# Decoder of two layers on eight cores: norm epsilon on VectorE, one pass for the time-step product, and linear attention's evictions and feature maps moved between engines

**Trace summary.** How to read it: one execution, slowest core, us unless ns; L and a number is a source line. 1 busy time by engine, 2 the same in 40 slices (tenths; PEclk the granted TensorE clock), 3 DMA queues, 4 the chain that set the end, 5 groups by cost and what they waited for, 6 DMA issues and landing times.

```text
span 470.6 us, 6951 instructions; the slowest of 8 cores (465.7 to 470.6 us)
## 1 busy us (share of the span) xinstructions
PE 432.8 (92%) x2146; PEld 284.3 (60%) x2146; DVE 343.7 (73%) x483; ACT 235.4 (50%) x345; POOL 157.5 (33%) x150
## 2 busy tenths in 40 slices
PE   3899999999999999999999999998949957999995
PEld 2667798665654444744444444448738436999994
DVE  2735749898883886899999999986994685446443
ACT  3544454663473456779888885511403441353420
POOL 2042331433550123024565565676820143000001
PEclk9899999999999997999999999998979997999999
DMA  7800007331150021000036000000053004445301
GB/s 200 258 1 1 1 1 239 102 92 46 50 163 20 1 44 24 1 0 1 1 80 212 0 1 0 1 0 1 26 185 148 0 3 164 148 157 203 135 1 45
DMA packets 9940, 32.44 MB, mean 69 GB/s; under 512 B 1824, under 2 KB 2336, under 8 KB 8624
## 3 DMA queue, kind: packets, MB, share of 16 engines
q1 hardware_dynamic: 9904, 31.99, 21.2%
HBM read 31.46 MB, written 0.52 MB: 68 GB/s over the span
## 4 chain that ended last, share of the span: by engine, by line
PE 77%; DVE 10%; issue 4%; DMA 3%; ACT 2%; POOL 2%; SPq 1%; DVEq 0%; POOLq 0%; ACTq 0%
PE psum L1252 12%; PE psum L110 8%; PE psum L111 8%; PE psum L112 8%; PE psum L1268 8%; PE psum L591 4%; PE psum L1285 3%; DMA r_raw<-in_wqkv 3%; PE psum L478 3%; PE psum L1781 3%; PE psum L534 3%; PE psum L625 3%; PE psum L546 2%; DVE s_state L1476 2%; PE psum L630 2%
## 5 line engine op out<-in xcount | busy, mean ns | idle before, releaser
L1252 PE MATMUL psum<-f_xT,f_w 128*128 128x512 f32 (+2 forms) x208 | 79.0, 533 | 0.3 <-ACT f_xT L1343 0.3
L139 POOL TENSOR_TENSOR var_eps<-mean_var,ln_eps 128x1 f32<-128x1 f32 x20 | 9.0, 449 | 159.0 <-DVE mean_var L132 159.0
L1252 PEld LDWEIGHTS psum<-f_xT,f_w 128*128 128x128 f32 x208 | 36.1, 190 | 37.6 <-issue 37.1
L1616 POOL TENSOR_TENSOR s_decay<-s_decay,s_u 128x1024 f32<-128x1024 f32 x16 | 34.9, 2179 | 46.2 <-DVE s_state L1476 26.2
L1412 ACT ACTIVATE s_decay<-s_dt,s_a 128x512 f32<-128x512 f32 x60 | 38.3, 712 | 9.6 <-DVE s_state L1476 9.5
L1476 DVE TENSOR_TENSOR_SCAN s_state<-s_decay,s_state 128x1028 f32<-128x1028 f32 x16 | 40.2, 2512 | 1.0
L1268 PE MATMUL psum<-f_down,f_hT 128*128 128x512 f32 x88 | 39.6, 598 | 0.0
L110 PE MATMUL psum<-w_xl,w_hi 128*128 128x256 f32 x128 | 37.7, 295 | 0.8 <-DVE w_xl L2187 0.8
L112 PE MATMUL psum<-w_xh,w_hi 128*128 128x256 f32 x128 | 37.1, 290 | 0.0
L111 PE MATMUL psum<-w_xh,w_lo 128*128 128x256 f32 x128 | 37.1, 290 | 0.0
L1624 POOL TENSOR_TENSOR s_y<-s_y,s_state 128x1024 f32<-128x1024 f32 x16 | 35.2, 2199 | 4.8 <-DVE s_state L1486 3.8
(11 more groups left out here) (216 smaller groups left out, 1025.2 us busy)
## 6 DMA issues: line engine op xcount, KB each, us to landing
w_raw<-in_w_chunks SPq DMA_DIRECT2D x8, 1536.0 KB, 7.5
f_scales<-in_f_scales SPq DMA_DIRECT2D x17, 256.0 KB, 3.5
r_raw<-in_wqkv SPq DMA_DIRECT2D x3, 1024.0 KB, 11.4
l_raw<-in_l_w SPq DMA_DIRECT2D x4, 768.0 KB, 10.2
f_words<-in_f_words SPq DMA_DIRECT2D x4, 512.0 KB, 7.6
x<-in_x SPq DMA_DIRECT2D x4, 256.0 KB, 4.6
r_wo<-in_wout SPq DMA_DIRECT2D x1, 1024.0 KB, 9.1
l_wo<-in_l_wo SPq DMA_DIRECT2D x1, 1024.0 KB, 5.9
```

The lines of the kernel that those rows point to most:

```text
L1252: done = nc.tensor.matmul(plan.psum((what, t))[:, tokens], k.f_w[:, col:col + P], k.f_xT[:, c, tokens], start=c == 0, stop=c == NE - 1)
L1616: k.nc.gpsimd.tensor_tensor(before, before, k.s_u[:, :, 0:BEFORE], ALU.mult).then_inc(k.s_weighed_ok, 1)
```

**Starting point.**

| | before |
|---|---|
| time, median of 2 | 473.04 us (472.5 to 473.57) |
| profiled execution: its time / span of its slowest core | 472.09 us / 470.6 us |
| spans of the 8 cores | 465.7 to 470.6 us |
| mean granted TensorE clock | 0.971 to 0.979 |
| busy: PE, VectorE, ScalarE, GpSimd | 432.8 (92%), 343.7 (73%), 235.4 (50%), 157.5 (33%) us |
| chain that ended last | PE 77%, VectorE 10%, issue 4%, DMA 3%, ScalarE 2%, GpSimd 2% |

**Task.**

```python
# x [4, 512, 512] float32, ctx_1024 [4, 512, 256] float32; all weights float32 but L0's packed FP4 feed-forward
x = layernorm(x + L0_attn(x))           # causal softmax attention with rotary positions
x = layernorm(x + L0_xattn(x, ctx))     # mixing by a softmax over features
x = layernorm(x + L0_ffn(x))            # FP4 weights, silu(gate) * up, RMS norm
x = layernorm(x + L1_attn(x))           # linear attention:
#   q, k, v = x @ Wq.T + bq, x @ Wk.T + bk, x @ Wv.T + bv
#   context = (elu(q) + 1) * cumsum((elu(k) + 1) * v, axis=tokens) * 32 ** -0.5;  return context @ Wo.T + bo
x = layernorm(x + L1_xattn(ctx, x))     # selective scan over ctx, gated by silu(x):
#   u = silu(conv(ctx @ in_proj.T) + conv_b);  dt_low [16], B [16], C [16] = x_proj @ u
#   dt = softplus(dt_proj @ dt_low + dt_proj_b)         # rank 16 -> 512 channels
#   state = state * exp(dt * A) + dt * u * B;  y = state . C + D * u;  return y * silu(x)
x = layernorm(x + L1_ffn(x))            # 512 -> 2048 -> 512, silu(gate) * up
# layernorm(x) = (x - mean) / sqrt(var + 1e-5), without scale or bias
```

**Patch.** Five things are done at once. (1) In the norms of layers 3, 4, 5 and in the last norm tile of every layer, VectorE adds epsilon behind bn_aggr. (2) The time step's product has its 16 rows stacked three times (weights high, low, high against rows high, high, low) as 48 float32r rows: one pass instead of a float32 product's; VectorE splits the weights during the first attention and subtracts the low rows of the projection. (3) In linear attention ScalarE makes relu(-x), relu(x) and exp(-relu(-x)) of q and k, and also evicts v with its bias for the first three blocks; GpSimd adds the two parts of a feature map; VectorE keeps v's product, the running sum and the context. GpSimd's bias additions are spread between its other work. (4) The thirds of the last feed-forward's first low weights come behind linear attention's products, ahead of its norms, no longer in the gate stage. (5) The last feed-forward's input is turned and split by token tile, no longer by pairs of features. New buffers (l_v, s_w_dt_hi, s_w_dt_raw, s_w_dt_r, s_pick, l_neg_bias) and semaphores are left out below.

```diff
@@ -125,20 +125,36 @@
     dve.wait_ge(k.norm_done[i % 2], norm_count(layer, i) + 1)
 
 
+def eps_on_vector(layer, i):
+    return layer > 2 or i == NT - 1
+
+
 def norm_moments(k, dve, layer, i, source=None):
     nc, s = k.nc, i % 2
     nc.vector.bn_stats(k.moments[:, s, :], k.summed[:, s, :] if source is None else source)
     nc.vector.drain()
-    nc.vector.bn_aggr(k.mean_var[:, s, :], k.moments[:, s, :]).then_inc(k.norm_var[s], 1)
+    if not eps_on_vector(layer, i):
+        nc.vector.bn_aggr(k.mean_var[:, s, :], k.moments[:, s, :]).then_inc(k.norm_var[s], 1)
+        return
+    nc.vector.bn_aggr(k.mean_var[:, s, :], k.moments[:, s, :])
+    nc.vector.drain()
+    nc.vector.tensor_scalar(k.var_eps[:, s:s + 1], k.mean_var[:, s, 1:2], LN_EPS, None, ALU.add).then_inc(k.norm_var[s], 1)
+
+
+def norm_eps_count(layer, i):
+
+    tiles = [(at, j) for at, tiles in enumerate((NT, NT, NT)) for j in range(tiles)]
+    return sum(not eps_on_vector(at, j) for at, j in tiles if j % 2 == i % 2 and (at, j) <= (layer, i))
 
 
 def norm_rstd(k, pool, layer, i):
 
     nc, s, n = k.nc, i % 2, norm_count(layer, i) + 1
     pool.wait_ge(k.norm_var[s], n)
-    nc.gpsimd.tensor_tensor(k.var_eps[:, s:s + 1], k.mean_var[:, s, 1:2], k.ln_eps[:, 0:1],
-                            ALU.add).then_inc(k.norm_eps[s], 1)
-    pool.wait_ge(k.norm_eps[s], n)
+    if not eps_on_vector(layer, i):
+        nc.gpsimd.tensor_tensor(k.var_eps[:, s:s + 1], k.mean_var[:, s, 1:2], k.ln_eps[:, 0:1],
+                                ALU.add).then_inc(k.norm_eps[s], 1)
+        pool.wait_ge(k.norm_eps[s], norm_eps_count(layer, i))
     nc.gpsimd.tensor_tensor(k.rstd[:, s:s + 1], k.var_eps[:, s:s + 1], k.minus_half[:, 0:1],
                             ALU.pow).then_inc(k.norm_rstd[s], 1)
...
@@ -931,6 +947,7 @@
         if n in BITS_AT:
             bits(k, dve, *BITS_AT[n])
         if n == INPUT_AT:
+            split_time_weights(k, dve)
...
@@ -1190,7 +1213,21 @@
     sp.dma_start(k.s_w_in[:], d["s_w_in"]).then_inc(k.s_w_in_in, 16)
     sp.dma_start(k.s_ctx[:], d["s_ctx"]).then_inc(k.s_ctx_in, 16)
     sp.dma_start(k.s_w_proj[:], d["s_w_proj"]).then_inc(k.s_w_proj_in, 16)
-    sp.dma_start(k.s_w_dt[DT_ROW:DT_ROW + DT_RANK, :], d["s_w_dt"]).then_inc(k.s_w_dt_in, 16)
+    sp.dma_start(k.s_w_dt[DT_ROW:DT_END, :], d["s_w_dt"]).then_inc(k.s_w_dt_in, 16)
+    sp.dma_start(k.s_pick[DT_ROW:DT_END, :], d["s_pick"]).then_inc(k.s_w_dt_in, 16)
+
+
+def split_time_weights(k, dve):
+
+    nc, rows = k.nc, slice(DT_ROW, DT_END)
+    dve.wait_ge(k.s_w_dt_in, 32)
+    nc.vector.tensor_copy(k.s_w_dt_hi[rows, :], k.s_w_dt[rows, :]).then_inc(k.s_w_dt_hi_ok, 1)
+    nc.vector.tensor_scalar(k.s_w_dt_raw[rows, :], k.s_w_dt[rows, :], k.s_pick[rows, 1:2], None,
+                            ALU.mult).then_inc(k.s_w_dt_raw_ok, 1)
+    dve.wait_ge(k.s_w_dt_hi_ok, 1)
+    dve.wait_ge(k.s_w_dt_raw_ok, 1)
+    nc.vector.scalar_tensor_tensor(k.s_w_dt_r[rows, :], k.s_w_dt_hi[rows, :].bitcast(F32), k.s_pick[rows, 0:1],
+                                   k.s_w_dt_raw[rows, :], ALU.mult, ALU.add).then_inc(k.s_w_dt_ok, 1)
 
...
@@ -1291,17 +1328,17 @@
...
-            done = nc.tensor.matmul(plan.psum("proj")[0:DT_ROW + DT_RANK, :], k.s_w_proj[:, t, :], k.s_u[:, t, :],
+            done = nc.tensor.matmul(plan.psum("proj")[0:DT_END, :], k.s_w_proj[:, t, :], k.s_u[:, t, :],
                                     start=t == 0, stop=t == NE - 1)
         plan.filled(done, "proj")
 
     def time_steps():
-        pe.wait_ge(k.s_w_dt_in, 16)
-        pe.wait_ge(k.s_low_ok, 1)
-        rows = slice(DT_ROW, DT_ROW + DT_RANK)
+        pe.wait_ge(k.s_w_dt_ok, 1)
+        pe.wait_ge(k.s_dt_split_ok, 1)
+        rows = slice(DT_ROW, DT_END)
         for t in range(NE):
             plan.wait_free(pe, ("dt", t))
-            plan.filled(nc.tensor.matmul(plan.psum(("dt", t)), k.s_w_dt[rows, t * P:(t + 1) * P], k.s_dt_low[rows, :],
+            plan.filled(nc.tensor.matmul(plan.psum(("dt", t)), k.s_w_dt_r[rows, t * P:(t + 1) * P], k.s_dt_low[rows, :],
                                          start=True, stop=True), ("dt", t))
 
...
@@ -1514,6 +1551,12 @@
         plan.wait_released(dve, ("ym", lt))
         norm_moments(k, dve, 1, lt)
 
+    def time_steps_low():
+        low = slice(DT_LOW, DT_END)
+        dve.wait_ge(k.s_low_ok, 1)
+        nc.vector.tensor_tensor(k.s_dt_low[low, :], plan.psum("proj")[low, :], k.s_dt_low[low, :].bitcast(F32),
+                                ALU.subtract).then_inc(k.s_dt_split_ok, 1)
+
     def rows_low():
         dve.wait_ge(k.s_hi_ok, 1)
         low = slice(DT_ROW // 2, DT_ROW)
@@ -1534,6 +1577,7 @@
     scale_down(k, dve, 1)
     norm_write(k, dve, 1, 0, 0)
     mixed(1)
+    time_steps_low()
     scale_down(k, dve, 2)
     norm_write(k, dve, 1, 1, 1)
     rows_low()
...
@@ -1807,16 +1853,26 @@
         plan.wait_full(act, tag)
         if e >= 2:
             act.wait_ge(k.l_phi_ok, 2 * e - 3 + part)
-        bias = k.l_bias[:, part, e:e + 1]
-        nc.scalar.activation(k.l_exp[:, part, e % 2, :], plan.psum(tag), ACT.Exp, bias=bias)
-        plan.released(nc.scalar.activation(k.l_relu[:, part, e % 2, :], plan.psum(tag), ACT.Relu, bias=bias), tag)
+        below = k.l_exp[:, part, e % 2, :]
+        nc.scalar.activation(below, plan.psum(tag), ACT.Relu, scale=-1.0,
+                             bias=k.l_neg_bias[:, part, e:e + 1]).then_inc(k.l_below_ok, 1)
+        plan.released(nc.scalar.activation(k.l_relu[:, part, e % 2, :], plan.psum(tag), ACT.Relu,
+                                           bias=k.l_bias[:, part, e:e + 1]), tag)
+        act.wait_ge(k.l_below_ok, 2 * e + part + 1)
+        nc.scalar.activation(below, below, ACT.Exp, scale=-1.0).then_inc(k.l_exp_ok, 1)
 
     linear_input_high(k, act, NT - 1)
     act.wait_ge(k.l_w_lo_ok, NE)
     act.wait_ge(k.l_bias_in, 16)
+    act.wait_ge(k.l_neg_bias_ok, 1)
     for e in range(NE):
         for part in range(2):
             features(e, part)
+        if e < NE - 1:
+            tag = ("qkv", e, 2)
+            plan.wait_full(act, tag)
+            plan.released(nc.scalar.activation(k.l_v[:, e, :], plan.psum(tag), ACT.Identity,
+                                               bias=k.l_bias[:, 2, e:e + 1]), tag)
...
@@ -1838,21 +1894,12 @@
 def linear_vector(k, dve):
     nc, plan = k.nc, k.l_plan
 
-    def feature_maps(e):
-        for part in range(2):
-            tag = ("qkv", e, part)
-            plan.wait_released(dve, tag)
-            nc.vector.scalar_tensor_tensor(k.l_phi[:, part, e % 2, :], k.l_exp[:, part, e % 2, :], 1.0,
-                                           k.l_relu[:, part, e % 2, :], ALU.min, ALU.add).then_inc(k.l_phi_ok, 1)
-
     def context(e):
-        feature_maps(e)
-        tag = ("qkv", e, 2)
-        plan.wait_full(dve, tag)
+        plan.wait_released(dve, ("qkv", e, 2))
         dve.wait_ge(k.l_phi_ok, e * 2 + 2)
-        plan.released(nc.vector.scalar_tensor_tensor(k.l_kv[:, e % 2, :], plan.psum(tag), k.l_bias[:, 2, e:e + 1],
-                                                     k.l_phi[:, 1, e % 2, :], ALU.add, ALU.mult), tag)
-        plan.wait_released(dve, tag)
+        nc.vector.tensor_tensor(k.l_kv[:, e % 2, :], k.l_v[:, e, :], k.l_phi[:, 1, e % 2, :],
+                                ALU.mult).then_inc(k.l_product_ok, 1)
+        dve.wait_ge(k.l_product_ok, e + 1)
         nc.vector.tensor_tensor_scan(k.l_kv_sum[:, e % 2, :], k.l_ones[:], k.l_kv[:, e % 2, :], 0.0, ALU.mult,
                                      ALU.add).then_inc(k.l_sum_ok, 1)
         dve.wait_ge(k.l_sum_ok, e + 1)
...
@@ -1905,6 +1951,7 @@
     last_product(1)
     last_sum(1)
     last_context(1)
+    wide_first_low(k, dve, nc.vector, 0)
     for tt in range(NT + 1):
         if tt < NT:
             plan.wait_full(dve, ("y", tt))
@@ -1925,6 +1972,15 @@
 def linear_gpsimd(k, pool):
     nc, plan = k.nc, k.l_plan
 
+    def feature_maps(e):
+        if e >= 2:
+            pool.wait_ge(k.l_ctx_ok, e - 1)
...
+            plan.wait_released(pool, ("qkv", e, part))
+            pool.wait_ge(k.l_exp_ok, 2 * e + part + 1)
+            nc.gpsimd.tensor_tensor(k.l_phi[:, part, e % 2, :], k.l_exp[:, part, e % 2, :],
+                                    k.l_relu[:, part, e % 2, :], ALU.add).then_inc(k.l_phi_ok, 1)
+
     def add_bias(tt):
         nc.gpsimd.tensor_tensor(k.x[:, tt, :], k.x[:, tt, :], k.l_out_bias[:], ALU.add).then_inc(k.l_x_bias_ok, 1)
 
@@ -1933,10 +1989,19 @@
     nc.gpsimd.memset(k.l_ones[:], 1.0).then_inc(k.l_ones_ok, 1)
     plan.wait_full(pool, ("xT3", NT - 1))
     pool.wait_ge(k.l_out_bias_in, 16)
-    for tt in range(NT):
-        add_bias(tt)
-    for n in range(DS - LATE, DS):
-        state_add(k, pool, n)
+    add_bias(0)
+    add_bias(1)
+    state_add(k, pool, DS - 3)
+    feature_maps(0)
+    state_add(k, pool, DS - 2)
+    add_bias(2)
+    add_bias(3)
+    state_add(k, pool, DS - 1)
+    for e in range(1, NE):
+        feature_maps(e)
+    pool.wait_ge(k.l_ctx_ok, NE + 1)
```

(69 more changed lines are left out.)

**Forecast.** The prediction took TensorE to bound the kernel (92% busy, 77% of the chain). Its terms, 7.5 + 3.3 + 2.5 + 0.6 = 13.9 us gained, gave 459.1 us, range 455.3 to 463.5.

**Effect.** The kernel now needs 2.1% less time.

| | before | after |
|---|---|---|
| time, median | 472.92 us (10 runs on the same chip) | 463.63 us (11 runs); ratio 0.9793, 95% interval 0.9782 to 0.9804 |
| median span of a core | 468.8 us (106 spans) | 460.5 us (82 spans) |
| profiled execution: span of its slowest core | 470.6 us | 461.3 us |
| mean granted TensorE clock, by core | 0.971 to 0.979 | 0.981 to 0.985 |
| busy: PE, VectorE, ScalarE, GpSimd | 432.8, 343.7, 235.4, 157.5 us | 429.0, 346.0, 240.9, 170.6 us |

0.9793 of 472.92 us is 463.1 us: 9.8 us gained, where 13.9 were forecast. By the median span the change is worth 468.8 - 460.5 = 8.3 us.

The account below looks back on a forecast made before the run.

Parts of the forecast that it names:

- the four terms of the sum: Whole kernel: linear attention 7.5 us, gate stage 3.3, time step's product 2.5, epsilon on VectorE 0.6, together 13.9 us gained.
- its 8.1 us for the stretch: Linear attention: TensorE's 6.5 us wait for the first v product's bank, plus 1.6 us of slower products behind it.
- The attention's net term: Linear attention: with ScalarE releasing every bank, 7.5 us counted of 8.1, since the feature maps pass through GpSimd.
- The milder rival: Linear attention: GpSimd limits it in part, half of the attention's gain is lost, giving 463 us; no separate chance given.
- The gate stage, 3.3 us forecast: Gate stage: moving the thirds of low weights ahead, into slack under the output products, and turning by tile saves 3.3 us.
- The time step's product, 2.5 us forecast: Time step: 4.52 us in eight pieces becomes four pieces of 0.23 to 0.43; 2.5 us counted, next norm's write arriving last.
- Epsilon on VectorE, 0.6 us forecast: Norms: epsilon on VectorE takes a hop off some three norms on the chain, 0.2 us each, 0.6 us.

**Why the forecast had the direction and overstated the gain.**

The changed kernel took 463.1 us (ratio 0.9793, 0.9782 to 0.9804) where 459.1 was forecast: a gain of 9.8 us instead of 13.9. That lies just inside the forecast's upper bound of 463.5 us, and a gain of over 2%, held to be 0.91 likely, came out as 2.07%, with an interval on both sides of 2%: the direction was right and the certainty about the size was too great. Each of the four terms of the sum came out smaller than forecast, the gate's by the most, and a gain that was in no term, 1.9 us in the last feed-forward, made up for part of it.

**The main cause of the gain: PSUM banks that ScalarE releases instead of VectorE.** Before, the first v product's bank waited behind VectorE's last scan states, and TensorE stood 6.5 us. With linear attention alone put back into the changed kernel, TensorE stood 6.6 us again, its q, k, v products took 45.1 instead of 36.8 us, and a core's median span rose from 460.5 to 465.4 us: 4.9 of the 8.3 us that the whole change is worth by that measure (one execution of it took 469.01 us: 5.9 of the 9.8 us). The forecast saw this wait and the half clock behind it; its 8.1 us for the stretch stands against 9.1 in the traces.

**The attention's net term, 7.5 us forecast, was 5.8: the term's allowance for GpSimd was too small.** The output products lost 3.3 us (14.1 to 17.4), where the forecast allowed 0.6 for the maps' way through GpSimd. The milder rival that it named, a part of the attention's gain lost to GpSimd, is what took place. That it had named 463 us, the time measured, is chance: it had half of the term lost, and the term lost 1.7 us of 7.5. GpSimd took 1.3 us for a map alone and up to 2.2 us beside VectorE; VectorE's product went from 0.75 to 1.70 us, its running sum from 1.22 to 2.13, and on the slowest core the third context was ready at 356.4 us, 2.2 us after TensorE had run out of work. Putting the second block's maps earlier in GpSimd's order changed nothing (460.8 us); summing all maps on VectorE brought the output products back to 14.2 us and the span to 457.85. So it is the pairing of the two engines on SBUF operands, with GpSimd's own load, and not the order that was tried. The two parts of that, GpSimd's load and the mutual slowing, were not told apart.

**The gate stage, 3.3 us forecast, got 0.7 us longer: the step that failed.** The forecast read 1.79 and 1.25 us of GpSimd's third of the next stage's low weights, on the chain, as time that moving it would give back, and two writes of 1.66 us as slowed by the next third. But the variance that GpSimd was wanted for was ready only at 386.93 us and its epsilon ran at 388.24: the third held up 1.3 us, and the 1.79 before that passed while TensorE and VectorE were still at work on the same tile. The two writes took 1.65 us with no third beside them too. What the forecast had not priced was TensorE's clock: on the slowest core the gate ran at 0.50 of the full clock from 374 to 380 us and again from 384 to 386.4, so that the turning products set the norm's start instead of the thirds. With TensorE's waits there filled by six unused products the clock stayed at 1.00, the gate took 12.9 to 13.0 us on every core instead of 15.0, and the span fell by 2.0 us. At the full clock the gate is thus 1.3 us shorter than the 14.3 before, the size of the wait that the third had caused; the rest of the forecast 3.3 was not there. Under the low clock even the 1.3 us did not show: with the thirds put back alone the ratio was the same, 0.9793.

**A gain that was not in the sum: 1.9 us in the last feed-forward.** On the slowest core its first products ran at half the clock before (392 to 398 us) and at 0.90 after. The low stretch moved from the feed-forward's head into the gate, as two of the eight cores had it before the change already. The two together went from 84.3 to 83.1 us. The forecast had no term for this: that it hid part of the gate's miss was luck. What tips the clock in one place or the other is open. The gate fell to half the clock on two of eight cores before the change, on all eight after it, on six of eight with the old attention put back, and on all eight with the thirds put back, so neither of these two alone brings it. The turning by tile comes behind the first low stretch (382.75 us against 374) and can't have brought that one; the epsilon of the gate's own norms was not tested.

**The time step's product, 2.5 us forecast, gave 1.4 to 1.6.** Put back alone, it cost 1.5 us of span and took 3.69 us at the full clock. The forecast's 4.52 us was that of one core, part of it at the half clock; on the other seven it took 3.69 or 3.70 us. Its successor takes 1.17. And part of the difference became a wait of 0.97 us ahead of the next tile's turning: the forecast had such a wait, but put it down to the tile's norm, and the trace names VectorE's subtraction behind it (the low rows of B and C), the last reader of the PSUM bank that the tile is turned into. 3.69 - 1.17 is 2.5 us, and less the 0.97 us of the wait it is 1.5.

**Epsilon on VectorE, 0.6 us forecast, gave next to nothing where it can be read off:** in the last norm, from the start of the second bn_aggr to that of the second write, it was 1.31 us before (466.05 to 467.36) and 1.19 us after (456.83 to 457.19 + 0.83, half of the 1.66 us of the two writes). VectorE's addition of 0.15 us replaces GpSimd's of 0.19 us.

4.9 us for the attention and 1.5 for the time step leave 1.9 of the 8.3 us. Turning by tile and the epsilon of the other norms were not run alone; that they share it is not shown.

**What to carry to other kernels.**

When TensorE waits for a PSUM bank, let an engine with an empty queue evict it: that was worth more than every other part here together. But count what the eviction to SBUF does to its reader: an operand that came from PSUM is then a second SBUF operand, and where GpSimd worked at the same time both engines' instructions grew longer (0.75 to 1.70 us, 2.2 to 4.2 us), so that here the cheap sum was better made by the engine that needed it next. When a chain shows a long instruction ahead of a step, look up when the step's own input was ready: only the time behind that can be won (here 1.3 of 3.04 us). Before pricing a chain of small steps, look at TensorE's idle time in it: the steps may be paid at half the clock, and products that nobody needs can cost less than they give back. And read a duration on several cores: the 4.52 us of one core was 3.69 us on the others.

**What was not expected of the hardware.**

- A GpSimd addition of 128x1024 took 2.2 us alone and 4.2 us beside VectorE's scan of the states; VectorE's running sum of 128x512 took 1.23 us alone and 2.13 beside GpSimd. Both engines lose in the same stretch, and in the two cases looked up the lengthened instruction ended about its usual time, or a little less, after the other engine's: GpSimd's addition at 338.15 us, 1.99 us after VectorE's scan of the state ended at 336.16 (usual 2.2), and with GpSimd's maps moved earlier a context of VectorE 0.55 us after GpSimd's addition (usual 0.69).
- Six unused products of 0.9 us each, put into two waits that had been about 2.3 us long, made the kernel 2.0 us faster.
- The clock is not decided by the stage's work alone: the same gate code took 13.1 us on two cores and 14.8 to 15.7 on six, in one execution, with the old attention.
